# Transposing the gated low-rank activations on the sync DMA queue instead of on TensorE

## The diff under test

`lora_turn` no longer uses TensorE, PSUM bank 7 and ScalarE. The sync engine waits for XAS and for the last reader of the XAST buffer, and issues one DMA transpose of 128x128 bf16 from XAS to XAST, which has a semaphore of its own for each of two buffers. VectorE's next write to an XAS buffer waits for the DMA transpose, two tiles back. The identity matrix and its load are gone. In the loop, `lora_turn(t + 1)` is called right after `lora_head(t + 1)`, before the stores of tile t in the sync engine's order.

```diff
-    IDENT = nc.alloc_sbuf_tensor("IDENT", [HD, HD], BF16)
...
-    t_ident = l_const[4].start(sp, IDENT[:, :], ident_d.ap())
...
-        dve.wait(xat_mm.get(t - 2))
+        dve.wait(xat_ready.get(t - 2))
...
+    l_turn = [Landing(nc, "turn%d" % i) for i in range(2)]
+
     def lora_turn(t):
-        pe.wait(xas_tok[t], bank_free[7], t_ident)
-        xat_mm[t] = pe.mark(lambda e: e.transpose(PSB[:, 7 * 1024:7 * 1024 + 128], XAS[t % 2], IDENT[:, :]))
-        act.wait(xat_mm[t], lora_done.get(t - 2))
-        xat_ready[t] = bank_free[7] = act.mark(
-            lambda e: e.activation(XAST[t % 2], PSB[:, 7 * 1024:7 * 1024 + 128], AF.Identity))
+
+        sp.wait(xas_tok[t], lora_done.get(t - 2))
+        land = l_turn[t % 2]
+        land.count += 16
+        sp.do(lambda e: e.dma_start_transpose(XAST[t % 2], XAS[t % 2]).then_inc(land.sem, 16))
+        xat_ready[t] = (land.name, land.sem, land.count)
...
                 ffn_half(t, 0)
                 if t + 1 < NT:
                     lora_head(t + 1)
+                    lora_turn(t + 1)
         if t + 1 < NT:
             ffn_half(t, 1)
-            lora_turn(t + 1)
             ffn_norm(t)
```

More of the change, by code:

```diff
@@ L775, in build_nc @@
     xat_ready = {}
-    xat_mm = {}
     def lora_head(t):
```

## What the kernel has to compute

```python
# x: [8, 2048, 2048] float32, one sequence a core; layernorm over the last axis, eps 1e-5
x = x + layernorm(attn(layernorm(x)))     # attn: FFT of q and kv per head, each spectrum normalised,
                                          # kv summed over positions, product, inverse FFT, @ W_o.T
x = x + layernorm(ffn(layernorm(x)))

def ffn(x):                               # the part that the change touches
    base = x @ W.T + b                                    # 2048 -> 2048
    logits = x @ gate_w.T + gate_b                        # 8 experts
    topk_logits, topk_idx = top_k(logits, 2)
    gates = softmax(topk_logits)
    xA = einsum('nd,erd->ner', x, lora_A)                 # 8 experts x rank 16 = 128 columns
    delta_all = einsum('ner,eor->neo', xA, lora_B)
    return base + sum(take(delta_all, topk_idx) * gates)  # over the two experts taken
```

## The kernel as it stood

| | |
|---|---|
| median of 3 runs | 1005.2 us (1004.21 to 1005.55) |
| profiled execution, its own time | 1004.66 us |
| its span on the slowest core | 1003.0 us (cores 1000.5 to 1003.0) |
| granted TensorE clock, mean by core | 0.996 to 0.998 |
| TensorE matmuls busy | 976.0 us, 97% of the span |
| VectorE busy | 592.1 us, 59% |
| ScalarE busy | 340.6 us, 34% |
| chain that ended last: TensorE, DMA | 92%, 6% |

### One profiled run, no edit

How to read it: one execution, slowest core, us unless ns; L and a number is a source line. 1 busy time by engine, 2 the same in 40 slices (tenths; PEclk the granted TensorE clock), 3 DMA queues, 4 the chain that set the end, 5 groups by cost and what they waited for, 6 DMA issues and landing times.

```text
span 1003.0 us, 14075 instructions; the slowest of 8 cores (1000.5 to 1003.0 us)
## 1 busy us (share of the span) xinstructions
PE 976.0 (97%) x5089; PEld 468.6 (47%) x5089; DVE 592.1 (59%) x856; ACT 340.6 (34%) x570; POOL 59.3 (6%) x114
## 2 busy tenths in 40 slices
PE   3999999999999999999999999999999999999996
PEld 2445444444444444444444444444444444444443
DVE  2135655445654466555468777667766656656566
ACT  5255766676667745555330000000000000000001
POOL 7000000000000000000001100000000000000000
PEclk9999999999999999999999999999999999999999
DMA  9996554665565222210089879889885324243232
GB/s 131 167 166 110 100 90 85 110 112 85 87 114 106 64 43 42 43 26 18 1 290 179 181 149 147 149 151 163 132 174 178 95 95 126 64 127 98 91 105 84
DMA packets 66964, 112.23 MB, mean 112 GB/s; under 512 B 37328, under 2 KB 45776, under 8 KB 64336
## 3 DMA queue, kind: packets, MB, share of 16 engines
q0 software_dynamic: 15840, 51.42, 34.4%
q1 hardware_dynamic: 51056, 59.91, 20.8%
HBM read 120.79 MB, written 33.55 MB: 154 GB/s over the span
## 4 chain that ended last, share of the span: by engine, by line
PE 92%; DMA 6%; POOL 1%; ACT 0%; DVE 0%; issue 0%; DVEq 0%; ACTq 0%; another core or an unknown queue 0%; POOLq 0%
PE PS L365 40%; PE PS L645 22%; PE PS L832 22%; DMA XT<-xt 5%; PE PS L299 3%; PE PS L784 2%; PE PS L323 1%; PE PS L839 1%; PE PS L404 1%; DMA WK<-wkv 1%; POOL XT L98 1%; PE PS L880 0%; ACT WK L260 0%; POOL WK L98 0%; ACT XT L912 0%
## 5 line engine op out<-in xcount | busy, mean ns | idle before, releaser
L365 PE MATMUL PS<-XT,WK 128*128 128x512 bf16 x2048 | 481.8, 380 | 2.0 <-DMA XT<-xt 2.0
L365 PEld LDWEIGHTS PS<-XT,WK 128*128 128x128 bf16 x2048 | 195.7, 98 | 219.2 <-issue 5.2
L645 PE MATMUL PS<-XT,VH 128*128 128x512 bf16 x1024 | 221.3, 379 | 0.0
L832 PE MATMUL PS<-WK,VH 128*128 128x512 bf16 x819 | 186.9, 379 | 0.0
L645 PEld LDWEIGHTS PS<-XT,VH 128*128 128x128 bf16 x1024 | 100.2, 98 | 120.7
L397 DVE TENSOR_TENSOR WK<-WK 128x1024 bf16<-128x1024 bf16 x60 | 41.5, 692 | 150.7 <-ACT WK L389 150.1
L832 PEld LDWEIGHTS PS<-WK,VH 128*128 128x128 bf16 x819 | 78.9, 98 | 91.0
L657 ACT ACTIVATE SM<-SM 128x1 f32<-128x1 f32 x48 | 14.2, 295 | 260.8 <-DVE SM L693 107.6
L281 ACT ACTIVATE WK<-PS 128x512 bf16<-128x512 f32 x116 | 68.2, 591 | 63.4 <-PE PS L299 62.0
L389 ACT ACTIVATE WK<-PS 128x1024 bf16<-128x1024 f32 x60 | 61.4, 1024 | 31.8 <-PE PS L365 28.3
L848 DVE TENSOR_TENSOR XT<-PS,XT 128x1024 f32<-128x1024 f32 x31 | 37.9, 1223 | 52.0 <-PE PS L815 47.9
(11 more groups left out here) (83 smaller groups left out, 622.0 us busy)
## 6 DMA issues: line engine op xcount, KB each, us to landing
out<-XT SPq DMA_DIRECT2D x15, 1024.0 KB, 5.4
WK<-wkv POOLq DMA_DIRECT2D x16, 512.0 KB, 6.3
WK<-wq POOLq DMA_DIRECT2D x16, 512.0 KB, 6.4
WK<-wot POOLq DMA_DIRECT2D x16, 512.0 KB, 8.4
wos<-VH SPq DMA_DIRECT2D x32, 256.0 KB, 9.0
XT<-wos SPq DMA_DIRECT2D x4, 2048.0 KB, 9.9
WK<-x POOLq DMA_DIRECT2D x16, 512.0 KB, 8.1
x1s<-WK SPq DMA_DIRECT2D x16, 512.0 KB, 5.7
```

Of the source, the lines that this page charges most:

```text
L365: return e.matmul(bank(bk + r), WF[s % 3][:, c * 256 + r * 128:c * 256 + (r + 1) * 128], XT[:, b * 8192 + c * 512:b * 8192 + (c + 1) * 512 ...
L645: return e.matmul(bank(bk), VH[:, c * 2048 + t * 128:c * 2048 + (t + 1) * 128], XT[:, nn * 8192 + c * 512:nn * 8192 + (c + 1) * 512], star ...
L832: pe.do(lambda e, c=c: e.matmul(bank(bk), VH[:, c * 2048 + t * 128:c * 2048 + (t + 1) * 128], wchunk(c, nn * 512, (nn + 1) * 512), start=( ...
```

## A guess before measuring

In the feed-forward stage TensorE has no gaps, so its time is the sum of its slots. 1005.2 - 1.0 (transposes) + 3.6 (first-tile wait) + 0.5 (later waits) = 1008.3 us, range 1004.2 to 1013.0.

## Timing with the edit

Change in run time: +0.38%.

With the change the kernel takes 1008.67 us (median; 1008.32 to 1009.41), before it 1004.94 us in the same runs: a ratio of 1.0038, 95% interval 1.0027 to 1.0049. It is slower by 3.7 us. The profiled execution took 1008.74 us, its slowest core 1007.2 us.

What follows compares the result with a forecast made beforehand.

Steps and rivals of the forecast that it cites:

- Sixteen transposes are worth 1.0 us, by the distance to the next start and not by their listed 0.22 us: Feed-forward stage, TensorE: the next matmul starts 0.06 us after each transpose, so removing sixteen saves 16 x 0.06 = 1.0 us.
- No wait in the steady tiles: Steady tiles: a transfer has 7.0 us before the low-rank product; a single block should land quicker than big transposes' 4.3-7.3.
- A wait of 3.6 us at the first tile: First tile: small transpose issued at 759.52 lands at 763.8, wanted at 760.19; TensorE stands 3.6 us, not given back.
- The sync engine, busy with the big transpose, is what holds the small one: First tile: last tile's big transpose holds the sync engine 6.73 us; if not held, the wait vanishes and time is 1004.2.
- Another 0.5 us of waits a tile or two later, where the gating finishes late: A tile or two after the first, where gating finishes late, another 0.5 us may be lost.
- Behind the wait TensorE goes on as before; the sum has no term for it: After the first tile's wait: the sum adds only 3.6 us for the wait and 0.5 us for later waits.

## Afterwards

### Why the prediction was right, and where it was right by luck

The main cause of the measured outcome, 1008.67 us against 1004.94: the first of the sixteen small transposes comes late, TensorE stands for it 3.1 to 4.1 us on the slowest cores, and then works at half its clock for some us, which costs 1.7 to 2.9 more. With that one tile put back on TensorE the kernel took 1003.87 us (ratio 0.9992); with that one tile alone on the sync queue it took 1009.54 (ratio 1.0044).

- The forecast was 1008.3 us, slower, in a range of 1004.2 to 1013.0. Direction and size were right, and so was the place.
- *Sixteen transposes are worth 1.0 us, by the distance to the next start and not by their listed 0.22 us.* Right. From the first low-rank product to the last TensorE needs 232.47 us where it needed 233.55, so 1.08 us are won: fifteen slots of 0.06, and some 0.2 in tile 2, where TensorE had waited for the gating. The spans of the two slowest cores differ by another 0.6 us behind the last product (8.69 against 9.26), but that stretch took anything from 8.66 to 9.69 us on the cores of the kernel before, of the changed one and of the one with tile 0 back on TensorE, so it is scatter and no gain.
- *No wait in the steady tiles.* Right on the slowest core: a small transpose lands 2.2 us after its issue, and is wanted 6.6 us after its data are ready.
- *A wait of 3.6 us at the first tile.* Right to half a us: 3.08 us on the slowest core. Two errors offset each other: the block lands in 2.3 us, not in the 4.3 that were taken over from the big transposes, but the sync engine was held 7.93 us, not 6.73. It was read from one core. The eight cores wait 0 to 4.05 us, and the slowest of them sets the time, so the spread over the cores belonged in the sum; it was there to be read before, with holds from 3.73 to 8.62 us.
- *The sync engine, busy with the big transpose, is what holds the small one.* Half right. Issued ahead of the big one, the small transpose still took up to 8.2 us to land and TensorE waited up to 2.88 us (1005.06 us in all). With 1.5 MB of residual loads moved behind it, and the order left alone, the sync engine was held 1.32 to 4.42 us, nothing waited at the first product, and the kernel took 1003.19 us. So loads in flight there hold both; what the bias and the stores in flight add was not tested. The Trainium skill ("DMA: Bandwidth & Descriptors", § Issuing engines are not separate DMA queues) says that the sequencer's time to initiate a DMA is usually small relative to the DMA itself; this trace differs, with 7.93 us of issue for a transfer that landed 10.0 us after its start.
- *Another 0.5 us of waits a tile or two later, where the gating finishes late.* Seen on one core of eight, 1.12 us in tile 2, and not on those that set the time.
- *Behind the wait TensorE goes on as before; the sum has no term for it.* This was the missing step. After the wait the granted clock of the slowest core was 0.50, the 1.2 GHz level, from 763 to 769 us, and that cost 2.86 us, nearly as much as the wait. With the wait mostly filled by matmuls whose result is thrown away, all eight cores of the one traced execution kept their clock at 1.00 there and the longest span was 1005.0 us, against 1007.2. The medians say it less clearly, 1007.30 us against 1008.67: the intervals of the two ratios overlap.

In terms, 3.6 + 0.5 - 1.0 = 3.1 us was forecast. Found on the slowest core, against the slowest before, was 3.08 + 2.86 - 1.08 = 4.9 us, less 0.7 from an earlier arrival (0.1) and the scatter of the last stretch (0.6): 4.2 us, from 1003.0 to 1007.2. The missing loss of 2.9 us was covered in part by a wait half a us shorter than forecast, a later wait of half a us that did not come on this core, and that scatter. The median moved by 3.7 us; that it came out within 0.4 us of the forecast was in part luck.

### What to carry to other kernels

Moving a small step from a saturated engine to a DMA queue costs that engine nothing in the steady state if the result is wanted later than it lands (here 6.6 us against 2.2). The gain can be small: here 1.1 us of TensorE's time, which the whole time hardly shows (ratio 0.9992, 0.9982 to 1.0002, with the first tile left on TensorE). The price is made at the first use, where the pipeline is not yet deep and the queues are full, so cost that place by itself, on every core. A wait of TensorE can have a second price, the stretch at the lower clock behind it (here behind waits of 3.04 to 4.56 us); look at the granted clock in windows of a few us, since the mean over the span hides it (0.994 here). Where a transfer is late, ask first what else is in flight: moving loads that were not needed yet cured it (1003.19 us), and issuing the small transfer ahead of the big one did so only in part (1005.06).

### What the runs showed of the hardware

- A DMA transpose of 128x128 bf16 took 1.08 us of the sync engine's time and landed 2.2 us after its issue in the steady tiles (medians). With a DMA share of 1.0 around it, it took up to 8.2 us to land. The Trainium skill ("VectorE: DVE Perf Modes", § The three transpose paths) gives 1309 ns for the DMA path and 390 ns for TensorE; here the DMA path took 2.2 us to landing, and the TensorE transpose, between other matmuls, held up the next by 0.06 us.
- The issue of a 128x2048 transpose kept the sync engine for 1.32 us with little else in flight (a DMA share of 0.20 to 0.33) and for up to 9.45 us at the last tile with a share of 1.0; the longest in these traces was 15.39 us, in the projection stage, with a share of 1.1. The small transpose behind it in program order went out only when it ended (760.62 behind a hold up to 760.53).
- Waits and clocks, core by core: behind waits of 3.04, 3.08, 3.10, 4.05 and 4.56 us the granted clock fell; behind waits of 2.05, 2.34 and 2.88 us it stayed at 1.00. The stretches at the lower level cost 1.2 to 2.9 us, against undisturbed cores of the same kernel.
